# A graph block on one core: both mirrors in a row, rows spread a V chunk sooner, the first Gauss sum and K's first split moved up

### What is the reference?

```python
h = jnp.maximum(_layernorm(x, axis=-1), 0.0)
# _L0_gnn_ref(h, adj, ...):
z_l = jnp.einsum('bnd,ed->bne', h, W_lang)
z_g = jnp.einsum('bnd,ed->bne', h, W_grav)
v = jnp.einsum('bnd,ed->bne', h, W_V)
zn = z_l / jnp.maximum(jnp.linalg.norm(z_l, axis=-1, keepdims=True), EPS)
A_l = jnp.maximum(jnp.einsum('bnd,bmd->bnm', zn, zn), 0.0) * not_eye
sq = jnp.sum(z_g * z_g, axis=-1, keepdims=True)
d2 = jnp.maximum(sq + jnp.swapaxes(sq, -1, -2) - 2.0 * jnp.einsum('bnd,bmd->bnm', z_g, z_g), 0.0)
A_g = jnp.exp(-d2 / (2.0 * sigma * sigma)) * not_eye
K = w_l * _row_stochastic_causal(A_l, adj) + (1.0 - w_l) * _row_stochastic_causal(A_g, adj)
x = x + jnp.einsum('bne,fe->bnf', jnp.einsum('bnm,bmd->bnd', K, v), W_O)
# second layer
h = jnp.maximum(_layernorm(x, axis=-1), 0.0)
x = x + jnp.einsum('bnf,nm->bmf', h, adj * adj) + bias
```

### What was edited?

The second mirror follows the first at once. The squared norms are spread after the first V chunk instead of the second, the inverse norms after the second instead of the third. VectorE's and ScalarE's orders follow: both graphs' diagonals and masks come in a row, the distances come after one V split, and the first Gauss sum of a pair is made in its own turn, ahead of the last V split, instead of in the next turn. In the next turn the rest of K's first half comes ahead of the rest of Y's third chunk.

```diff
 # TensorE, one_pair
                 mirror(p, 0)
+                mirror(p, 1)
                 if first:
                     pe.wait_ge(S["c_vo_half"], DC)
                 project_v(p, (0,), first)
-                mirror(p, 1)
+                spread_squares(p, first)
                 project_v(p, (1,), first)
-                spread_squares(p, first)
-                project_v(p, (2,), first)
                 spread_norms(p)
-                project_v(p, (3,), first)
+                project_v(p, (2, 3), first)
 # ScalarE, one_pair
-                split_hi(p, "mm_v", "v_lo", v[0], "v_hi", (0, 1))
+                split_hi(p, "mm_v", "v_lo", v[0], "v_hi", (0,))
                 copy_sq_rows(p)
                 clamp_distance(p, 0)
                 clamp_distance(p, 1)
-                split_hi(p, "mm_v", "v_lo", v[0], "v_hi", (2,))
+                split_hi(p, "mm_v", "v_lo", v[0], "v_hi", (1,))
                 gauss(p, 0)
                 gauss(p, 1)
-                split_hi(p, "mm_v", "v_lo", v[0], "v_hi", (3,))
+                split_hi(p, "mm_v", "v_lo", v[0], "v_hi", (2, 3))
 # VectorE, kernel_and_y
-                split_y(p, L, (0,))
-                sum_gauss(q, 0)
-                split_y(p, L, (1,))
+                split_y(p, L, (0, 1))
                 sum_gauss(q, 1)
                 split_y(p, L, (2, 3))
                 mix(q, 0)
                 mix(q, 1)
-                split_y(p, G, (0, 1, 2))
-                kernel_lo(q)
+                split_y(p, G, (0, 1))
+                kernel_lo(q, (0,))
+                split_y(p, G, (2,))
+                kernel_lo(q, (1,))
                 split_y(p, G, (3,))
 # VectorE, one_pair
                 diagonals(p, 0)
+                diagonals(p, 1)
                 mask_cosine(p, 0)
+                mask_cosine(p, 1)
                 split_lo(p, "v_hi", "v_lo", v, "v_lo", (0,))
-                diagonals(p, 1)
-                mask_cosine(p, 1)
-                split_lo(p, "v_hi", "v_lo", v, "v_lo", (1,))
                 distance(p, 0)
                 distance(p, 1)
-                split_lo(p, "v_hi", "v_lo", v, "v_lo", (2,))
+                split_lo(p, "v_hi", "v_lo", v, "v_lo", (1,))
                 sum_cosine(p)
                 factor_l(p)
+                split_lo(p, "v_hi", "v_lo", v, "v_lo", (2,))
+                sum_gauss(p, 0)
                 split_lo(p, "v_hi", "v_lo", v, "v_lo", (3,))
```

### Where does the old version spend its time?

How to read it: one execution, slowest core, us unless ns; L and a number is a source line. 1 busy time by engine, 2 the same in 40 slices (tenths; PEclk the granted TensorE clock), 3 DMA queues, 4 the chain that set the end, 5 groups by cost and what they waited for, 6 DMA issues and landing times.

```text
span 836.4 us, 12617 instructions
## 1 busy us (share of the span) xinstructions
PE 817.1 (98%) x3972; PEld 676.1 (81%) x3972; DVE 614.1 (73%) x1684; ACT 391.4 (47%) x699; POOL 252.0 (30%) x290
## 2 busy tenths in 40 slices
PE   8999999999999999999999999999999999999974
PEld 8888888888888888888888888888888888888852
DVE  5836868687777858777785867878586777958466
ACT  4735463554445355444536445353644535364242
POOL 1001151523424151342316134331513333151124
PEclk9999999999999999999999999999999999999986
DMA  8101003020200202020020202002020201101002
GB/s 277 52 0 51 1 1 101 1 101 0 87 14 6 94 0 100 0 100 0 16 84 0 100 0 100 0 26 74 0 100 0 100 0 48 52 0 51 1 0 102
DMA packets 22323, 38.53 MB, mean 46 GB/s; under 512 B 2464, under 2 KB 4768, under 8 KB 22304
## 3 DMA queue, kind: packets, MB, share of 16 engines
q1 hardware_dynamic: 22304, 38.28, 13.3%
HBM read 21.50 MB, written 16.78 MB: 46 GB/s over the span
## 4 chain that ended last, share of the span: by engine, by line
PE 95%; DVE 3%; ACT 1%; issue 1%; POOL 0%; DVEq 0%; POOLq 0%
PE ring L253 38%; PE gram L253 21%; PE ring L329 9%; PE gram L329 5%; PE gram L331 4%; PE ring L331 4%; PE gram L357 3%; PE gram L309 2%; PE gram L386 2%; PE rows L364 2%; PE gram L285 1%; PE ring L309 1%; DVE st L711 1%; PE rows L482 0%; PE ring L274 0%
## 5 line engine op out<-in xcount | busy, mean ns | idle before, releaser
L562 ACT ACTIVATE q_sb<-gram 128x512 f32<-128x512 f32 x64 | 38.0, 594 | 161.3 <-PE gram L253 161.3
L253 PE MATMUL ring<-w_vo_hi,hT_hi 128*128 128x512 f32 x256 | 105.1, 411 | 0.0
L689 DVE TENSOR_TENSOR v_lo<-ring,v_hi 128x512 fp32r<-128x512 f32 x64 | 44.2, 690 | 76.7 <-ACT v_hi L523 76.7
L253 PE MATMUL ring<-w_vo_half,hT_lo 128*128 128x512 f32 x256 | 100.5, 393 | 0.0
L253 PE MATMUL ring<-w_vo_lo,hT_hi 128*128 128x512 f32 x256 | 100.4, 392 | 0.0
L253 PE MATMUL gram<-y_hi,hT_hi 128*128 128x512 f32 x256 | 99.7, 389 | 0.0
L253 PE MATMUL gram<-y_hi,hT_lo 128*128 128x512 f32 x256 | 99.6, 389 | 0.0
L253 PE MATMUL gram<-y_lo,hT_hi 128*128 128x512 f32 x256 | 99.6, 389 | 0.0
L523 ACT ACTIVATE y_hi<-ring 128x512 fp32r<-128x512 f32 x86 | 50.9, 593 | 72.9 <-PE ring L331 62.9
L815 DVE SCALAR_TENSOR_TENSOR h1s_lo<-h,h1s_hi 128x512 fp32r<-128x512 f32 x64 | 45.5, 715 | 49.4 <-POOL h L199 49.1
L1024 POOL TENSOR_SCALAR c_ve<-mv 128x4 f32<-128x4 f32 (+1 forms) x17 | 4.5, 265 | 251.4 <-DVE mv L722 251.4
(11 more groups left out here) (177 smaller groups left out, 1934.6 us busy)
## 6 DMA issues: line engine op xcount, KB each, us to landing
x_in<-in_x SPq DMA_DIRECT2D x64, 256.0 KB, 2.9
out<-x SPq DMA_DIRECT2D x60, 256.0 KB, 2.0
kernels<-in_w_lang_t SPq DMA_DIRECT2D x2, 512.0 KB, 3.9
x<-in_w_grav_t SPq DMA_DIRECT2D x2, 512.0 KB, 7.0
x_in<-in_w_v SPq DMA_DIRECT2D x1, 1024.0 KB, 9.7
q_sb<-in_w_o_t SPq DMA_DIRECT2D x1, 1024.0 KB, 11.7
out<-x_in SPq DMA_DIRECT2D x4, 256.0 KB, 3.2
adj_raw<-in_adj SPq DMA_DIRECT2D x1, 256.0 KB, 7.6
```

The lines of the kernel that those rows point to most:

```text
L253: mm = pe.matmul(dst, lhs(a, t), rhs(b, t), start=(t == 0 and (a, b) == passes[0]), stop=(t == terms - 1 and (a, b) == passes[-1]))
L562: act.activation(q_sb[:, c, :], GRAMS[c], ACT.Copy).then_inc(S["q_copied"], 1)
L689: dve.tensor_tensor(dst, src, f(hi), ALU.subtract).then_inc(S[done], 1)
```

### How long did it take before?

| what | value |
|---|---|
| median of 3 runs | 836.61 us |
| the profiled execution: its own time, and its span | 838.5 us, 836.4 us |
| TensorE busy | 817.1 us (98%) |
| VectorE, ScalarE, GpSimd busy | 614.1, 391.4, 252.0 us (73%, 47%, 30%) |
| TensorE busy from 150 to 750 us | 600.00 of 600 us, granted clock 1.00 |
| chain of waits, by engine | PE 95%, DVE 3%, ACT 1%, issue 1% |
| longest wait of TensorE | 5.3 us, once, for VectorE's mixing of K (last pair) |
| mean matmul of V, first pass, against second and third | 411 ns against 392 and 393 ns |

### What happened to the run time?

New time over old: 0.9967, so close to no change.

The changed kernel takes 834.47 us (median of 14 runs, 832.86 to 835.79); beside it the kernel before took 837.29 us (median of 14). The ratio is 0.9967, 95% interval 0.9958 to 0.9976: 2.8 us faster.

A forecast was written before the change was run, and what follows sets the result against it. The prediction took TensorE, 98% busy, to bound the kernel. From 836.6 us it took 4.2 for the stalls behind K and added 1.5 for the mirrors, giving 833.9 us, range 832.0 to 836.2.

The forecast's parts named there:

- TensorE bounds the loop, and only gaps between stages can move: Whole loop: TensorE 98% busy, 48.4 us per middle pair, no matmul removed; only short stalls, times about 14 pairs, can move.
- Two stalls behind K: Attention matmuls 5.44 us early, 5.66 middle; K's eight transposes 0.87 and 0.95; both stalls should go, 14 x 0.30 = 4.2 us.
- The attention's stall: At the attention's 24 matmuls: a 0.22 us wait for K's rest, which the weight load follows after 0.35 us idle.
- two cures for one stall: K's first rest ahead of Y's third: about 0.6 us sooner; first Gauss sum moved away: mixing about a microsecond sooner.
- The mirrors in a row: Second mirror waits 0.2 us for the last copy; one transpose-to-matmul change saves 0.1 us; net loss 0.1 x 15 = 1.5 us.
- Row spreads and V splits meet slack: Earlier row spreads and reordered V splits were claimed to meet slack; no time was put on them.
- the fear that the Gauss sum would hold up V's fourth rest: Gauss sum between V's third and fourth rest delays second output's bank 0.5 us a pair; near 839 us; slower: 0.06.

### Why was the prediction right, and where its terms were off?

The main cause of the measured 2.8 us is that the first Gauss sum of a pair left VectorE's work ahead of K's mixing. Moved by itself, to the end of its own turn, with the mirrors and the splits of K as before, it shortened the loop, measured from the second pair's first Gram product to the last pair's (13 turns), by 3.44 us, from 673.58 to 670.14; the whole change shortened it by 2.96.

- **TensorE bounds the loop, and only gaps between stages can move.** Right. No matmul went away, and all stages but those of K and the mirrors kept their length to 0.01 us. The page could not show the gaps: it had TensorE's matmuls busy for 600.00 of 600 us, because their ends are modelled. An early pair beside a middle one showed them.
- **Two stalls behind K, 0.30 us a pair over 14 pairs, 4.2 us.** The mechanism was right, the size a little large. Before, the fifth turn's weight load started 0.05 us behind the end of K's mixing, and the attention's first load 0.07 us behind the end of K's first rest; in the changed kernel both inputs are there about 0.5 us or more ahead of the load. By starts the turns of K lost 0.07 us, the chunk of Y ahead of the attention 0.08 and the attention 0.10, together 0.25 a pair in the mean of 13. The prediction took lengths of pieces in the chain of waits, 0.08 and 0.22, and counted 14 full stalls: 12 pairs had one, the fourth pair lost only 0.03, and the last pair's head 0.07.
- **The attention's stall goes through K's first rest, put ahead of Y's third, and the mixing a microsecond sooner.** Here the prediction named two cures for one stall and gave the first of them to the swap. The runs part them. With the swap alone the attention fell to 5.448 us and the turns stayed at 0.864, and the kernel took 835.79 us (ratio 0.9983). With the swap undone in the changed kernel the attention stayed at 5.444 us and the kernel took 833.81 us (0.9955). So the swap is a cure on its own and worth nothing behind the moved Gauss sum, because K's rest then lands about 0.4 us before the weight load that wants it.
- **The mirrors in a row: 0.2 us of stall less 0.1 us saved, 1.5 us lost over 15 pairs.** This is the mis-sized term, and both of its parts were wrong. The late input was there: the ninth weight load waited for the last copy and started 0.08 us late. But the transposes lost only 0.03 us by it, since a load runs ahead of its matmul. And nothing was saved: V's first matmul is shown 0.48 us long, but it starts 0.03 us after the last transpose where the transposes follow each other at 0.11, and its successor comes at 0.32 instead of 0.23; early and late cancel. Alone this part measured a ratio of 1.0003 (0.9994 to 1.0013) and 0.47 us on the stretch, 0.03 a pair.
- **Row spreads and V splits meet slack; the fear that the Gauss sum would hold up V's fourth rest.** Right as far as it goes: in the changed kernel the Gauss sum's last step ends near 411.0, V's fourth rest runs from 411.63, released by ScalarE's rounding and not by the sum, and lands at 412.32; the products that take its bank begin at about 413.

On the same stretch the gain was put 0.8 us too high and the loss 1.0 us too high, and the two errors met in the sum: 2.7 us off 836.6 forecast, 2.8 off 837.29 measured. That they came so near is in part luck.

On the weight loads behind these stalls, the Trainium skill, "TensorE: Matmul & The Clock Gate", section "Step-by-step: what each phase is for", says that the engine pulls a weight load ahead of matmuls in flight, so that the next weights load while the present matmul runs. This trace agrees: in the changed kernel's attention a load starts 0.23 us ahead of its matmul (428.75 and 428.98). In the kernel before, behind the wait for K's rest, the load at 430.71 has its matmul at 430.74: the lead is used up. So a late load cost TensorE less than its own delay in all three places: 0.08 us late at the mirrors cost 0.03, 0.13 at the turns of K 0.08, and 0.31 at the attention 0.18.

### What carries over to other kernels?

Where an engine looks wholly busy, compare the same stage in an early and in a late turn by distances of starts: gaps of 0.1 us stand out there and in no list of waits. When one late producer holds several consumers, free the engine that makes it (here by moving a sum of 1.4 us out from ahead of the mixing) before reordering the consumers; a second cure for the same stall adds nothing. Before putting two like stages in a row to save a passage between modes, look at more than one matmul of it: here the long first matmul hid an early start, nothing was saved, and the second stage's late input cost 0.03 us a pair. The best kernel of these runs has the Gauss sum moved and nothing else (832.4 us).

### What did the runs show of the hardware?

A stream of 128x128 float32 transposes runs at 0.109 us from start to start, though each is shown 0.27 us long. Coming back from it to float32r matmuls cost nothing that could be seen: the first matmul starts 0.03 us after the last transpose and the second 0.32 us after the first (398.83 to 399.15), 0.35 together, where the paces of the two streams, 0.11 and 0.23, make 0.34.

From the end of the operation that made its input to the start of TensorE's waiting weight load passed 0.05 us, behind VectorE's mixing (428.25 to 428.30) as behind ScalarE's copy (397.93 to 397.98), and 0.07 behind K's first rest (430.64 to 430.71), each alike to 0.002 us in all middle pairs that waited.

The end of the kernel is not a constant. From the last pair's first Gram product to the end of the span the six traces took 63.35 to 66.37 us, a spread larger than the whole gain of this change, and the granted clock differs. In the kernel before, and in the one with the mirrors alone (whose last pair is not touched), the same five microseconds near the end had, by the windows (us, then busy us and instructions of TensorE's matmuls, its weight loads, VectorE, ScalarE, GpSimd, then the granted clock, the DMA share and GB/s):

```profile
825.00:830.00 5.00, 2.50 (x6) 1.49 (x5) 4.68 (x7) 0.58 (x1) 2.79 (x3) 0.50 0.18 61
```

```profile
825.00:830.00 5.00, 2.97 (x10) 1.90 (x9) 4.77 (x8) 0.11 (x1) 2.55 (x2) 0.84 0.26 93
```

0.50 is the lower of the clock's two levels, 1.2 of 2.4 GHz. At it most of the kernel's last eight matmuls started 0.43 us apart, at 1.00 0.23. Through the loop, where TensorE never paused for long, it stayed at 1.00 in all traces; the end, where it waits for VectorE, has both levels, and which stretch meets which differs between executions. What decides it was not tried.
